# Causal attention: two key tiles in one exponential, value pieces and maxima dealt anew to the slots

**Profiler page.** One profiled execution on the slowest core, in us unless ns is written; L12 is line 12 of the kernel. 1 busy time (PEld: TensorE's weight loads), 2 busy tenths in 40 slices (PEclk: granted clock), 3 DMA queues, 4 the chain that ended last, 5 costly groups with the idle time before them and its releaser, 6 DMA issues. The chain is left out here.

```text
span 5890.5 us, 152994 instructions
## 1 busy us (share of the span) xinstructions
PE 5148.2 (87%) x45612; PEld 1973.1 (33%) x45644; DVE 4775.4 (81%) x9029; ACT 4258.3 (72%) x8551; POOL 1259.1 (21%) x2879
## 2 busy tenths in 40 slices
PE   7988888888888888688869999999999999999677
PEld 4642222222222222366622222222222222222366
DVE  5548777777777778399989999999999999999255
ACT  3436667776777767455539999999999999999432
POOL 0003333333333333266630000000000000000243
PEclk8988878988889888799969999999999999999899
DMA  5551111111111111465521111111111111110365
GB/s 153 187 163 45 53 49 57 56 56 49 53 56 56 56 57 42 121 172 168 166 61 34 30 32 34 35 34 35 35 34 30 32 34 34 34 35 25 115 192 171
DMA packets 376857, 424.45 MB, mean 72 GB/s; under 512 B 113456, under 2 KB 274768, under 8 KB 376048
## 3 DMA queue, kind: packets, MB, share of 16 engines
q1 hardware_dynamic: 376048, 414.38, 23.9%
HBM read 233.73 MB, written 178.26 MB: 70 GB/s over the span
## 5 line engine op out<-in xcount | busy, mean ns | idle before, releaser
L1342 DVE TENSOR_REDUCE b_bank_max<-b_scores 128x2 f32<-128x1024 f32 x2048 | 2338.3, 1213 | 85.6 <-PE b_scores L1185 84.3
L1292 ACT ACTIVATE b_probs<-b_scores_t 128x512 f32<-128x512 f32 x4096 | 2227.2, 597 | 205.6 <-PE b_scores_t L1198 162.8
L1292 ACT ACTIVATE a_probs<-a_scores_t 128x512 f32<-128x512 f32 (+3 forms) x3072 | 1342.3, 490 | 596.2 <-PE a_scores_t L1198 566.9
L1220 PE MATMUL b_out_acc<-b_probs,b_v_ones 128*32 128x256 f32 x16384 | 1323.8, 395 | 57.2 <-ACT b_out_tile L1275 55.8
L1336 DVE CUSTOM_DVE_ANT_0 a_added<-a_scores,hide 128x128 bf16<-128x128 f32 (+3 forms) x2048 | 903.3, 486 | 281.0 <-PE a_scores L1185 247.2
L1220 PE MATMUL a_out_acc<-a_probs,a_v_ones 128*32 128x256 f32 (+1 forms) x10240 | 866.1, 414 | 28.2 <-ACT a_probs L1292 26.1
L1198 PE MATMUL b_scores_t<-b_q_ops,b_k_ops 50*128 50x512 f16 x4096 | 807.7, 391 | 55.2 <-issue 41.6
L1185 PE MATMUL b_scores<-b_k_ops,b_q_ops 48*128 48x512 f16 x4096 | 801.0, 388 | 44.4 <-DVE b_bank_max L1342 26.4
L1134 POOL TENSOR_SCALAR_AFFINE_SELECT a_probs<-a_probs 128x128 f32<-128x128 f32 x2048 | 581.4, 292 | 867.1 <-ACT a_probs L1292 833.4
L1342 DVE TENSOR_REDUCE a_bank_max<-a_scores 128x2 f32<-128x1024 f32 x512 | 625.8, 1222 | 170.3 <-PE a_scores L1185 165.4
L1198 PE MATMUL a_scores_t<-a_q_ops,a_k_ops 50*128 50x512 f16 (+3 forms) x3072 | 571.7, 369 | 139.5 <-ACT a_probs L1292 80.6
(11 more groups left out here) (141 smaller groups left out, 4239.1 us busy)
## 6 DMA issues: line engine op xcount, KB each, us to landing
t_x_tile<-in_x SPq DMA_DIRECT2D x64, 512.0 KB, 4.4
attended_a<-a_out_tile SPq DMA_DIRECT2D x64, 512.0 KB, 3.4
attended_b<-b_out_tile SPq DMA_DIRECT2D x64, 512.0 KB, 2.7
a_q_ops<-q_parts_a SPq DMA_DIRECT2D x384, 64.0 KB, 2.4
a_k_ops<-k_parts_a SPq DMA_DIRECT2D x384, 64.0 KB, 2.4
b_q_ops<-q_parts_b SPq DMA_DIRECT2D x384, 64.0 KB, 2.1
q_parts_a<-t_part SPq DMA_DIRECT2D x128, 128.0 KB, 3.4
k_parts_a<-t_part SPq DMA_DIRECT2D x128, 128.0 KB, 2.2
```

The costliest lines, as they stand in the source:

```text
L1220: mm = nc.tensor.matmul(out_acc[32 * j:32 * j + 32, a:z], v_ones[g][:, i, j % KH, :], probs[n % NB_BUF][:, j, a - first:z - first], start= ...
L1292: nc.scalar.activation(probs[n % NB_BUF][:, j, 0:hi - lo], scores_t[(G * NB * g + x) % ST][:, 0:hi - lo], ACT.Exp, scale=unscale[G * g + j ...
L1342: ins = nc.vector.tensor_reduce(dst, bank[:, :, 0:hi - lo], AX.X, ALU.max)
```

**Timings so far.**

| | before |
|---|---|
| median of 3 runs | 5906.38 us |
| the profiled execution's own time | 5892.39 us |
| its span | 5890.5 us |
| PE busy | 5148.2 us (87%) |
| DVE (VectorE) busy | 4775.4 us (81%) |
| ACT (ScalarE) busy | 4258.3 us (72%) |
| POOL (GpSimd) busy | 1259.1 us (21%) |
| granted TensorE clock, mean | 0.924 of full speed |

**Reference program.**

```python
# x: (16, 1024, 256), 16 heads of 16
x = x + attn_a(layernorm(x))     # causal, each head with its own K and V
x = x + ffn(layernorm(x))
x = x + attn_b(layernorm(x))     # not causal, RoPE, K and V shared by 4 heads
x = x + ffn(layernorm(x))

def attn_a(x):                   # the part that the change touches
    q, k, v = split(x @ W_qkv.T)
    s = q @ k.T * 16 ** -0.5
    s = where(upper triangle above the diagonal, -inf, s)
    return (softmax(s) @ v) @ W_out.T
```

**Modification.** Per half of the queries, the causal layer has three narrow blocks (384, 256 and 128 queries wide). The 384 and the 128 now share one PSUM bank and one exponential; the 256 stays alone. A group has 10 blocks and 20 slots instead of 12 and 24. Value pieces are held in one list and dealt one to a slot, no earlier than two blocks after their scores; maxima units are dealt to half slots by the estimated VectorE time of the units ahead of them, before or after the slot's value piece. `probs` buffers are counted on over the groups, and the output copy stands where the last piece of its half is due.

```diff
-    BLOCKS = [(h, i, max(seen_by(i)[0], h * BANK), (h + 1) * BANK) for h in range(HALVES) for i in range(NT)
-              if seen_by(i)[0] < (h + 1) * BANK]
+    BLOCKS = []
+    for h in range(HALVES):
+        seen = [(i, max(seen_by(i)[0], h * BANK), (h + 1) * BANK) for i in range(NT) if seen_by(i)[0] < (h + 1) * BANK]
+        whole = [(h, [(i, lo, hi, 0)]) for i, lo, hi in seen if hi - lo == BANK]
+        rest = [(i, lo, hi) for i, lo, hi in seen if hi - lo < BANK]
+        if rest:
+            wide, half, narrow = rest
+            whole += [(h, [wide + (0,), narrow + (wide[2] - wide[1],)]), (h, [half + (0,)])]
+        BLOCKS += whole
     NB = len(BLOCKS)
+    WIDTH = [sum(hi - lo for i, lo, hi, at in tiles) for h, tiles in BLOCKS]
...
-    PIECES = [cuts(lo - h * BANK, BANK, BANK // 2) for h, i, lo, hi in BLOCKS]
-    NP = sum(len(pieces) for pieces in PIECES)
+    SLOTS = NB * PAIRS
+    PIECES = []
+    for n, (h, tiles) in enumerate(BLOCKS):
+        for i, lo, hi, at in tiles:
+            for a, z in cuts(lo - h * BANK, BANK, BANK // 2):
+                PIECES.append((n, i, a, at + a - (lo - h * BANK), z - a, not PIECES or PIECES[-1][0] != n))
+    NP = len(PIECES)
+    PIECE_AT = [max(PAIRS * (piece[0] + LAG), p * SLOTS // NP + PAIRS * LAG) for p, piece in enumerate(PIECES)]
...
     def units_by_slot():
 
         spent = [2 * (75 + 1.04 * (hi - lo)) if causal and hi == P * (i + 1) else 1150 for jj, i, lo, hi in UNITS]
         spent = spent[HEAD_START:] + spent[:HEAD_START]
-        given = [2 * (95 + 0.87 * (hi - lo)) for h, i, lo, hi in BLOCKS for jj in range(PAIRS)]
-        counts = []
-        for slot in range(len(given)):
-            share = sum(given[:slot + 1]) / sum(given) * sum(spent) + 1
-            counts.append(sum(1 for n in range(U) if sum(spent[:n + 1]) <= share))
-        return [0] + counts
-
-    TAKEN = units_by_slot()
+        return [int(2 * SLOTS * sum(spent[:n]) / sum(spent)) for n in range(U)]
+    UNIT_AT = units_by_slot()
+    COPY_AT = [max(at for at, piece in zip(PIECE_AT, PIECES) if piece[0] == ENDS[h]) // PAIRS + 1 for h in range(HALVES)]
...
                 def transposed_scores(b, g, n, jj):
...
-                    for side in range(2):
-                        rows = slice(SIDE * side, SIDE * side + ROWS)
-                        mm = nc.tensor.matmul(scores_t[(G * NB * g + first + side) % ST][:, 0:hi - lo],
-                                              k_ops[g][rows, jj % KP, P * i:P * (i + 1)], q_ops[g][rows, jj, lo:hi],
-                                              start=True, stop=True)
+                    for i, lo, hi, at in BLOCKS[n][1]:
+                        for side in range(2):
+                            rows = slice(SIDE * side, SIDE * side + ROWS)
+                            mm = nc.tensor.matmul(scores_t[(G * NB * g + first + side) % ST][:, at:at + hi - lo],
+                                                  k_ops[g][rows, jj % KP, P * i:P * (i + 1)], q_ops[g][rows, jj, lo:hi],
+                                                  start=True, stop=True)
                     mm.then_inc(scores_t_ready, 2)
...
-                    for n in range(NB):
-                        for jj in range(PAIRS):
-                            transposed_scores(b, g, n, jj)
-                            for unit in units[TAKEN[PAIRS * n + jj]:TAKEN[PAIRS * n + jj + 1]]:
+                    for slot in range(SLOTS):
+                        transposed_scores(b, g, slot // PAIRS, slot % PAIRS)
+                        for unit, at in zip(units, UNIT_AT):
+                            if unit and at == 2 * slot:
                                 max_unit(*unit)
-                            if n >= LAG:
-                                weigh_values(b, g, n - LAG, jj)
-                            elif before:
-                                weigh_values(*before, NB + n - LAG, jj)
+                        for p in range(NP):
+                            if PIECE_AT[p] == slot:
+                                weigh_values(b, g, p)
+                            elif before and PIECE_AT[p] == slot + SLOTS:
+                                weigh_values(*before, p)
+                        for unit, at in zip(units, UNIT_AT):
+                            if unit and at == 2 * slot + 1:
+                                max_unit(*unit)
```

More of the change, by code:

```diff
@@ L975, in attention_phase @@
     U = len(UNITS)
-    BLOCKS = [(h, i, max(seen_by(i)[0], h * BANK), (h + 1) * BANK) for h in range(HALVES) for i in range(NT)
-              if seen_by(i)[0] < (h + 1) * BANK]
+    BLOCKS = []
[7 more added lines that the diff above has]
+        BLOCKS += whole
     NB = len(BLOCKS)
+    WIDTH = [sum(hi - lo for i, lo, hi, at in tiles) for h, tiles in BLOCKS]
     ENDS = [max(n for n, block in enumerate(BLOCKS) if block[0] == h) for h in range(HALVES)]
-    DIAGONAL = [causal and lo == P * i for h, i, lo, hi in BLOCKS]
-    ND = sum(DIAGONAL)
+    DIAGONAL = [[at for i, lo, hi, at in tiles if causal and lo == P * i] for h, tiles in BLOCKS]
+    ND = sum(len(tiles) for tiles in DIAGONAL)
     HEAD_START = U // 2
     TURN_AFTER = U // 6
-    PIECES = [cuts(lo - h * BANK, BANK, BANK // 2) for h, i, lo, hi in BLOCKS]
-    NP = sum(len(pieces) for pieces in PIECES)
+    SLOTS = NB * PAIRS
[6 more added lines that the diff above has]
+    PIECE_AT = [max(PAIRS * (piece[0] + LAG), p * SLOTS // NP + PAIRS * LAG) for p, piece in enumerate(PIECES)]
     def pieces_to(n):
-        return sum(len(pieces) for pieces in PIECES[:n])
+        return sum(1 for piece in PIECES if piece[0] < n)
     def units_by_slot():
@@ L1132, in hide_later_keys @@
                                 apart(pool, const["spare"])
[L1133 to L1136, removed]
+                                for at in DIAGONAL[n]:
+                                    diagonal = probs[(g * NB + n) % NB_BUF][:, j, at:at + P]
+                                    nc.gpsimd.affine_select(out=diagonal, in_=diagonal,
+                                                            compare_op=ALU.is_ge, fill=0.0, base=0, pattern=[[1, P]],
+                                                            channel_multiplier=-1).then_inc(hidden, 1)
                 def split_maxima(b, g):
@@ L1190, in transposed_scores @@
                 def transposed_scores(b, g, n, jj):
-                    h, i, lo, hi = BLOCKS[n]
                     first = G * n + 2 * jj
@@ L1201, in transposed_scores, with weigh_values @@
                     mm.then_inc(scores_t_ready, 2)
-                def weigh_values(b, g, n, jj):
+                def weigh_values(b, g, p):
                     group = b * NG + g
[L1206 to L1210, removed]
+                    n, i, to, at, queries, first = PIECES[p]
+                    if first:
                         if n == 0:
@@ L1212, in weigh_values @@
                             pe.wait_ge(v_ready, group + 1)
-                        if i == 0:
-                            pe.wait_ge(out_copied, HALVES * group + h + 1)
+                        if n in (0, ENDS[0] + 1):
+                            pe.wait_ge(out_copied, HALVES * group + BLOCKS[n][0] + 1)
                         pe.wait_ge(probs_ready, G * (NB * group + n + 1) + 1)
                         if DIAGONAL[n]:
-                            pe.wait_ge(hidden, G * (ND * group + sum(DIAGONAL[:n + 1])))
@@ L1218, in weigh_values @@
-                    a, z = PIECES[n][k]
+                            pe.wait_ge(hidden, G * (ND * group + sum(len(tiles) for tiles in DIAGONAL[:n + 1])))
                     for j in range(G):
-                        mm = nc.tensor.matmul(out_acc[32 * j:32 * j + 32, a:z],
-                                              v_ones[g][:, i, j % KH, :], probs[n % NB_BUF][:, j, a - first:z - first],
-                                              start=(i == 0 and k == 0), stop=True, skip_group_check=True)
+                        mm = nc.tensor.matmul(out_acc[32 * j:32 * j + 32, to:to + queries],
+                                              v_ones[g][:, i, j % KH, :], probs[(g * NB + n) % NB_BUF][:, j, at:at + queries],
+                                              start=(first and n in (0, ENDS[0] + 1)), stop=True, skip_group_check=True)
@@ L1229, in window @@
                     for ahead, ns in ((1, range(HEAD_START, U)), (2, range(HEAD_START))):
-                        if not (last and g + ahead >= NG):
-                            units += [(b + (g + ahead) // NG, (g + ahead) % NG, n) for n in ns]
-                    for n in range(NB):
-                        for jj in range(PAIRS):
-                            transposed_scores(b, g, n, jj)
-                            for unit in units[TAKEN[PAIRS * n + jj]:TAKEN[PAIRS * n + jj + 1]]:
-                                max_unit(*unit)
-                            if n >= LAG:
-                                weigh_values(b, g, n - LAG, jj)
-                            elif before:
```

(30 more changed lines are left out.)

**Effect.** The edit saved 3.2% of the run time.

The changed kernel takes 5712.53 us (5707.2 to 5732.99) where the kernel before takes 5904.35 us, a ratio of 0.9678 with a 95% interval from 0.9643 to 0.9713: 192 us less, where the forecast was 166 us less. The profiled execution has a span of 5712.9 us (5715.48 us by its own time). The first fence has two stretches of it, with the columns of the earlier trace rows.

What follows compares the result with a forecast made beforehand. The prediction took the causal layer to be bound by engines waiting by turns, with TensorE stuck in its own order. Even dealing, 40% of a 410 us gain, would save 165 us, giving 5740 us, range 5630 to 5880.

Steps and rivals of the forecast that it cites:

- No engine is full; the causal layer is bound by waits in TensorE's own order: Causal layer: of 300 us TensorE is busy 252.6, VectorE 227.8, ScalarE 209.5; engines wait for each other by turns.
- The exponentials saved are worth 1.3 us a group, 86 us in all: Causal layer, ScalarE: eight exponentials fewer a group at 167 ns each, 1.3 us a group, 86 us in all.
- That alone is worth little: Causal layer: removing eight exponentials a group, 86 us in all, gains little by itself, since ScalarE isn't full.
- The second layer at VectorE's share of 0.966 bounds the gain at 410 us; 40% of it, 165 us: Causal layer: at that share a group takes 23.6 us, not 30, a 410 us gain; 40% taken, 2.6 us a group.
- The second layer keeps its order, so its time should stay: Second layer: all blocks are whole, so the new tables give the old order and its time stays unchanged.
- The way to a slower end: TensorE waits before a piece in half the slots, 0.1 us more in each of 1280: about 6030 us; slower chance 0.06.

**Why the prediction was right, and which terms were off.**

The table sets out the kernels that were run. Layer times are from the first to the last output copy of the profiled execution; VectorE's idle time is the sum ahead of its two groups of maxima in the causal layer, and the clock is TensorE's granted clock from 600 to 2100 us.

| exponential | maxima units | value pieces | time, us | causal layer | VectorE idle | clock | second layer |
|---|---|---|---|---|---|---|---|
| separate | old | old (before) | 5902.64 | 1931.7 | 451.3 | 0.87 | 2395.6 |
| shared | old | old | 5963.48 | 1970.9 | 488.5 | 0.85 | 2432.8 |
| separate | new | old | 5811.37 | 1859.9 | 368.7 | 0.85 | 2394.2 |
| shared | old | new | 5829.96 | 1847.4 | 366.0 | 0.90 | 2438.7 |
| shared | new | old | 5750.30 | 1760.6 | 283.5 | 0.93 | 2429.8 |
| shared | new, whole slots | new | 5778.72 | 1781.2 | 315.9 | 0.92 | 2435.6 |
| shared | new | new (the change) | 5712.53 | 1723.5 | 245.7 | 0.93 | 2432.8 |
| as the change, 39 instructions more ahead of the second layer | | | 5674.51 | 1722.8 | 244.8 | 0.93 | 2398.6 |

The first row is the median beside the next four kernels; beside the change the kernel before took 5904.35 us, beside the kernels with whole slots and with 39 instructions more 5891.53 us.

**The main cause.** The change shortens the causal layer by 208.2 us because TensorE works in a new order, above all because the maxima units, whose scores VectorE waits for, are dealt anew. With the units put back alone the kernel took 5829.96 us instead of 5712.53, 117 us more, and VectorE's wait ahead of the long maxima was 160.0 us again instead of 18.0 (170.3 before the change). The new dealing without the other two parts brings 91 us. With the units in the same slots but always ahead of the value piece the kernel took 5778.72 us, so 66 of the 117 us are the half slots. The pieces, one to a slot, are worth 38 us (5750.30 with them put back).

VectorE's work stayed and its idle time ahead of the maxima fell from 451.3 to 245.7 us, 205.6 us less; in every row of the table the causal layer less that idle time is 1465 to 1491 us. That sum fits the account but can't name the cause: ScalarE's exponentials, work and idle time ahead of them together, fell by as much, from 1938.5 to 1730.9 us. The kernels with parts put back name it.

**"No engine is full; the causal layer is bound by waits in TensorE's own order": right.** The units and the pieces are the same matmuls in another order, and they carry most of the gain. The wait that was named, TensorE waiting for VectorE with the next scores behind it, moves with the units: from 600 to 2100 us TensorE's matmuls waited 98.3 us for VectorE before and 30.3 with the new dealing alone, and 139.2 with the old dealing put back into the changed kernel, where they wait 96.8. The shared exponential alone adds to it (153.7 us), so over the whole change it hardly fell, and what fell was their wait for ScalarE, from 80.0 to 24.1 us.

**"The exponentials saved are worth 1.3 us a group, 86 us in all": mis-sized.** The causal exponentials took 1342.3 us before and 1283.6 after, 58.7 us less. The term was built from the mean durations of single exponentials, 488 + 275 - 596 = 167 ns. In the trace neighbouring exponentials overlap, and busy time divided by the count counts that once: 68.0/156 + 34.8/156 - 260.7/480 us = 436 + 223 - 543 = 116 ns, and 512 of these are 59 us.

**"That alone is worth little": right in its words, but it missed how the parts hang together.** The shared exponential alone made the kernel 61 us slower (5963.48 us): 37.2 us in the second layer, which it doesn't touch, and 39.2 in the causal layer, where TensorE's stops at the loop's turns came to 76.9 us instead of 49.9. With one piece to a slot and the units still dealt the old way the kernel took 5829.96 us. Beside the new dealing of the units the shared exponential shortens the causal layer by 99.3 us (1859.9 to 1760.6), more than the 59 us of ScalarE's work. So the parts don't add: the units' dealing is worth 71.8 us in the causal layer without the merge and 210.3 us with it, the pieces 123.5 us with the old units and 37.1 with the new. New pieces with new units, but without the merge, weren't run.

**"The second layer at VectorE's share of 0.966 bounds the gain at 410 us; 40% of it, 165 us": right in kind, too low in size for the layer.** The causal layer gained 208.2 us, 51% of the 410. VectorE is busy 255.7 of 300 us, a share of 0.85. The 40% had no row behind it.

**"The second layer keeps its order, so its time should stay": wrong.** It took 37.2 us more with the same instructions in the same order. With 39 idle instructions put ahead of it on TensorE, so that its code stands as far from the program's start as before, it took 34.2 us less, and the whole 5674.51 us. The group at the turn of its loop, by the mean distance of the stores of its output from the ones ahead over the loop's 14 turns, takes 43.0 us in the changed kernel, 40.7 with the 39 instructions and 40.5 before. In the changed kernel TensorE stops a second time 2 us past the turn, for 1.15 us at one of them, with nothing in the profile that it waits for. So it is where the code stands on TensorE that costs the time; by which mechanism stays open. The queue that brings instructions carried 421 packets before, 439 in the changed kernel and 426 with the 39 instructions.

The Trainium skill, "Runtime: NRT & Kernel Launch", section "Instruction fetch mechanics", says that instructions come in blocks of 16 KiB and that a taken branch out of the pages at hand stalls until its target has been fetched. The trace agrees as far as it goes: 7.19 MB in 439 packets are 16.4 KB each, and the stops stand at the turn. The same section calls the crossing of a block's border mostly hidden. If the second stop of 1.15 us is such a crossing, it was not; no run here shows that it is one.

**The way to a slower end, "TensorE waits for VectorE ahead of the pieces, 0.1 us more in each of 1280 slots": the arrangement is slower, the wait isn't shown.** Putting all units ahead of the pieces cost 66 us, 0.05 us in each of 1280 slots, which are all the slots of the layer and not half of them. But from 600 to 2100 us TensorE's matmuls then waited 100.7 us for VectorE, where the changed kernel has 96.8; their wait for `probs` ahead of the values grew from 4.2 to 31.9 us.

That the total came so close is luck in part, because two errors stood against each other: the causal layer's gain was taken 43 us too small (165 for 208.2), and 37 us given back in the second layer weren't foreseen. The two layers together make 171.0 of the 177 us between the two profiled executions; the medians lie 192 us apart, since the profiled one of before was shorter than its median.

**What stays open.** The granted clock from 600 to 2100 us rose from 0.87 to 0.93, and TensorE was busy 1261.4 and 1282.9 of those 1500 us. Taken over the whole causal layer, an estimate from these shares, TensorE's busy time fell by some 150 us for the same matmuls and its idle time by some 58. So a large part of the gain may come by way of shorter matmuls, and whether the order raised the clock the runs don't show. The clock isn't needed for all of it: the kernel with the new units alone had 0.85, and its causal layer was 71.8 us shorter. The kernel with the pieces put back had 0.93 as the change has, so their 38 us aren't the clock. With the units put back the clock was 0.90, and by the same estimate 49 of the 124 us by which the causal layer was longer are TensorE's busy time.

The causal layer's own loop may hold more. In every kernel with the shared exponential TensorE stops twice at each of its 14 turns, for 40.6 + 36.8 us in the changed kernel, where the kernel before stops once, 49.9 us in all. The 39 instructions stand behind that loop and left it as it was (40.2 + 37.0). Whether its code placed otherwise would lose the second stop wasn't run.

**What to carry to other kernels.**

When no engine is full, look at the order in which the shared engine serves the others: the row that told the largest part of this change from the others was the idle time ahead of one VectorE group, 170.3 us before and 18.0 after, while its busy time stayed. A part that saves work can gain nothing alone: the shared exponential alone made the kernel 61 us slower, and beside the new dealing of the units it shortened the causal layer by 99.3 us. Before such a loss is put down to the order, look for it layer by layer and at the turns of the loops: 37.2 us of it stood in a layer that nobody had touched, and 27.0 us at the causal loop's turns. Take the saving of a shorter chain of instructions from busy time over count, and not from the mean of one.

**What the runs showed of the hardware that was not expected.**

Where a loop's code stands changes the time of its turn: 39 instructions more on TensorE, ahead of the loop and waited for by nothing, took the group at the turn from 43.0 to 40.7 us at each of 14 turns, and the layer from 2432.8 to 2398.6 us. Exponentials of 512 columns last 596 ns each, but 480 of them in the causal layer kept ScalarE busy for 260.7 us, 543 ns each, since neighbours overlap.
